# Cross attention: sums of weighted values packed into one PSUM bank, three banks for the exponentials' scores, row tiles in pairs

## What was changed

Each head's 9 columns of V (8 and a one) now stand in 18 columns, of which the other 9 are zero: on the left for the heads of groups 0 and 1, on the right for those of 2 and 3; the groups g and g+2 so add into the same columns of one bank, with 18 output rows of each column tile. The bank that this frees goes to `scores_two` in stages 1 to 3. Its matmuls alternate between the two row tiles, and it waits once for both. TensorE's order in a chunk becomes `scores_two(g)`, `scores_one(g)`, `values(g-1)`. The maxima of the first chunk for query block 1 go from the start of stage 1 to the end of stage 0. V's tiles and transfers double in size, its ones and its copy are done in two instructions each, and V's weight is loaded in two transfers with permuted columns.

```diff
+VW = 2 * (DK + 1)
...
+def v_slot(head):
+    return head % NP // 4 * NP + head // NP * 4 + head % 4
...
-        v_dram = nc.dram_tensor("v_scratch", [NCE + 4, KC, H * (DK + 1)], F32).ap()
+        v_dram = nc.dram_tensor("v_scratch", [NCE + 4, KC, H * VW], F32).ap()
...
-            oacc = sb("oacc", [P, NB, NG, QB], F32, cross)
+            oacc = sb("oacc", [P, NB, 2, QB], F32, cross)
...
-            S1, S2, AC = 0, 4, 6
+            S1, S2, AC = 0, 4, 7
             S1_START, P_START = 6, 6
...
+                def v_part(s, part):
+                    return vv[:, s, NP * VW * part:NP * VW * part + NP * VW].rearrange(
+                        "k (h c) -> k h c", c=VW)[:, :, (DK + 1) * part:(DK + 1) * part + DK + 1]
...
+                    nc.gpsimd.memset(vv[:, :, :], 0.0).then_inc(bias_cleared, 1)
...
                     def ones(s):
-                        nc.gpsimd.tensor_copy(vv[:, s, :, DK:DK + 1],
-                                              valid[:, s, :].unsqueeze(1).broadcast_to([KC, H, 1])
-                                              ).then_inc(ones_ready, 1)
+                        for part in range(2):
+                            last = nc.gpsimd.tensor_copy(v_part(s, part)[:, :, DK:DK + 1],
+                                                         valid[:, s, :].unsqueeze(1).broadcast_to([KC, NP, 1]))
+                        last.then_inc(ones_ready, 1)
...
-                        nc.gpsimd.tensor_copy(v_last[:, :, :], vv[:, s, :, :]).then_inc(v_copied, 1)
+                        nc.gpsimd.tensor_copy(v_last[:, :], vv[:, s, :]).then_inc(v_copied, 1)
...
-                    sp.dma_start(wv[:, :], a["WvT"]).then_inc(w_in, 16)
+                    for half in range(2):
+                        sp.dma_start(wv[:, :].rearrange("p (a h c) -> p a h c", a=2, h=2)[:, :, half, :],
+                                     a["WvT"][:, D // 2 * half:D // 2 * half + D // 2].rearrange(
+                                         "p (a c) -> p a c", a=2)).then_inc(w_in, 16)
...
                     close_stage(dve, own, 0)
+                    reduce_scores(dve, 1, 0, 1)
...
-                        nc.scalar.copy(vv[:, s, :, 0:DK], vbank(s).rearrange("k (h d) -> k h d", d=DK)
-                                       ).then_inc(v_ready, 1)
+                        for part in range(2):
+                            last = nc.scalar.copy(v_part(s, part)[:, :, 0:DK],
+                                                  vbank(s)[:, D // 2 * part:D // 2 * part + D // 2].rearrange(
+                                                      "k (h d) -> k h d", d=DK))
+                        last.then_inc(v_ready, 1)
...
+                    pe.wait_ge(copied, 1)
+                    pe.wait_ge(q_loaded, 16)
+                    for g in range(NG):
+                        scores_one(pe, 0, lambda r, pair: k_first[r, pair, :], g, 1)
...
+                v_two = sb("v_two", [KC, 2, H * VW], F32, ph)
...
-                def s2_banks(stage):
-                    return 2 if stage < NB else 4
-                def s2_bank(stage, i):
-                    return S2 + i % 2 if stage < NB else i % 4
+                def s2_bank(stage, g, b):
+                    if stage == NB:
+                        return 2 * (g % 2) + b
+                    return S2 + (1 + g % 2 if b else 0)
+                S2_START = 3
...
-                        def scores_two(c, k_tile, g, banks=range(2)):
-                            for b in banks:
-                                pe.wait_ge(z["s2_free"], c * 8 + (2 * g + b + 1))
-                                r = slice(ROWS * b, ROWS * b + ROWS)
-                                for jj in range(2):
-                                    bank = s2_bank(stage, 2 * g + b)
-                                    last = nc.tensor.matmul(ps[0:KC, bank, QB * jj:QB * jj + QB],
-                                                            k_tile(r, 2 * g + jj), q_all[r, 2 * g + jj, q2:q2 + QB],
-                                                            start=True, stop=True)
-                                last.then_inc(z["s2_ready"], 1)
+                        def scores_two(c, k_tile, g):
+                            pe.wait_ge(z["s2_free"], c * 8 + (2 * g + (1 if stage < NB else 0) + 1))
+                            for jj in range(2):
+                                for b in range(2):
+                                    r = slice(ROWS * b, ROWS * b + ROWS)
+                                    last = nc.tensor.matmul(
+                                        ps[0:KC, s2_bank(stage, g, b), QB * jj:QB * jj + QB],
+                                        k_tile(r, 2 * g + jj), q_all[r, 2 * g + jj, q2:q2 + QB],
+                                        start=True, stop=True)
+                                    if jj == 1:
+                                        last.then_inc(z["s2_ready"], 1)
                         def values(c, v_tile, g):
-                            pe.wait_ge(z["s2_free"], c * 8 + (2 * g + 2 + s2_banks(stage)))
+                            pe.wait_ge(z["s2_free"], c * 8 + (2 * g + 2 + S2_START))
                             for j in range(4):
+                                v = VW * v_slot(head_of(g, j // 2, j % 2))
                                 last = nc.tensor.matmul(
-                                    ps[32 * j:32 * j + DK + 1, AC + g // 2, QB * (g % 2):QB * (g % 2) + QB],
-                                    v_tile(head_of(g, j // 2, j % 2)), probs[:, g % 2, j, :], start=False, stop=True,
+                                    ps[32 * j:32 * j + VW, AC, QB * (g % 2):QB * (g % 2) + QB],
+                                    v_tile(slice(v, v + VW)), probs[:, g % 2, j, :], start=False, stop=True,
                                     skip_group_check=True, tile_position=(0, 32 * j))
                             last.then_inc(z["p_free"], 1)
...
-                        if stage == 1:
-                            for g in range(NG):
-                                scores_one(pe, 0, first, g, stage)
                         if two:
                             if stage > 1:
                                 pe.wait_ge(oacc_saved, stage - 1)
-                            for b in range(2):
-                                nc.tensor.matmul(ps[:, AC + b, :], zeros[:, 0:P], zeros[:, :], start=True, stop=True)
+                            nc.tensor.matmul(ps[:, AC, :], zeros[:, 0:P], zeros[:, :], start=True, stop=True)
...
                             for g in range(NG):
-                                if one and g == 1:
-                                    scores_one(pe, c + 1, k1, g, stage, heads=(0,))
-                                if two:
-                                    scores_two(c, k2, g, range(1 if g == 1 and one else 2))
-                                    if g > 1 or g and not one:
-                                        values(c, v2, g - 1)
+                                scores_two(c, k2, g)
                                 if one:
                                     if g == 0:
                                         pe.wait_ge(z[f"k_one_in{s}"], (c - s) * 8 + 16)
-                                    scores_one(pe, c + 1, k1, g, stage, heads=(1,) if g == 1 else range(2))
-                                if two and one and g == 1:
-                                    scores_two(c, k2, g, (1,))
+                                    scores_one(pe, c + 1, k1, g, stage)
+                                if g:
                                     values(c, v2, g - 1)
-                            if two:
-                                values(c, v2, NG - 1)
+                            values(c, v2, NG - 1)
                         each_chunk(pe, m, body)
                         if one:
                             transpose_maxima(pe, stage, n)
                         for g in range(NG + 1):
-                            if two and g < NG:
+                            if g < NG:
                                 scores_two(m, last_k, g)
-                            if two and g:
-                                values(m, lambda head: v_last[:, head, :], g - 1)
-                            if stage + 1 < NB and g < NG:
-                                scores_one(pe, 0, first, g, stage + 1)
+                                if stage + 1 < NB:
+                                    scores_one(pe, 0, first, g, stage + 1)
+                            if g:
+                                values(m, lambda cols: v_last[:, cols], g - 1)
...
-                        nc.scalar.copy(oacc[:, stage - 1, :, :].rearrange("p (b g) q -> p b (g q)", b=2),
-                                       ps[:, AC:AC + 2, :]).then_inc(oacc_saved, 1)
...
+                        if stage > 1:
+                            reduce_scores(dve, stage, 0, 1)
...
-                        for g in range(NG):
+                        for g in range(2):
```

(44 more changed lines are left out.)

## The computation

```python
# x: 1024 x 128, ctx: 6404 x 128, 16 heads of 8
q = heads(layernorm(x) @ Wq.T + bq); k = heads(ctx @ Wk.T + bk); v = heads(ctx @ Wv.T + bv)
scores = einsum('bhqd,bhkd->bhqk', q, k) / sqrt(8)
scores = where(mask == 0, -1e9, scores)
o = einsum('bhqk,bhkd->bhqd', softmax(scores), v)
x = x + tanh(g_xattn) * (o @ Wo.T + bo)
```

## Where the time went without the edit

| what | before |
| --- | --- |
| device time, median of 3 runs | 774.42 us (770.55 to 775.3) |
| the profiled execution's own time | 769.25 us |
| its span in the trace | 767.4 us |
| busy: TensorE, VectorE, ScalarE, GpSimd | 626.8, 474.3, 389.8, 291.5 us |
| stage 0 with setup, up to its last maxima | about 106 us |
| stages 1 to 3 (last parts of the maxima at 105.5 and 321.1 us) | 215.6 us |
| stage 4, up to the copy of its sums | 321.1 to 385.3 us |
| one maximum over a group (L274) | 160 times, mean 1206 ns |
| one exponential of 126x512 (L1009) | 320 times, mean 596 ns |
| ScalarE idle before L1009, most of it behind TensorE's L917 | 109.1 us |
| V chunk copied to SBUF in stage 0 (L663) | 11 times, median 266 ns |
| V chunk loaded from DRAM (L815) | 36 times, 70.9 KB |

### Its profile

The page is one execution under the profiler, slowest core; times in us unless marked ns, Lnnn a source line. Parts: engine busy times, 40 slices in busy tenths (PEclk is TensorE's granted clock), DMA queues, the critical chain, the costliest instruction groups (busy, mean ns, idle before and its releaser), DMA issues. The chain is left out here.

```text
span 767.4 us, 17017 instructions
## 1 busy us (share of the span) xinstructions
PE 626.8 (82%) x5276; PEld 386.0 (50%) x5276; DVE 474.3 (62%) x765; ACT 389.8 (51%) x913; POOL 291.5 (38%) x313
## 2 busy tenths in 40 slices
PE   3588827897999899777755979999998759999995
PEld 1355513443444344322244755555557638888884
DVE  5177757686688778400057687777773446666665
ACT  1354504675677577567711215656562235666662
POOL 3566639000000000000005364444442138888883
PEclk9799957899899999789996998999999769999999
DMA  5552218331332233022211000000000045555540
GB/s 116 135 163 71 73 40 214 93 92 33 94 93 62 68 104 106 17 58 53 76 36 33 1 0 1 1 1 1 1 1 1 1 164 165 174 187 174 169 136 27
DMA packets 49739, 58.29 MB, mean 76 GB/s; under 512 B 15168, under 2 KB 43530, under 8 KB 49690
## 3 DMA queue, kind: packets, MB, share of 16 engines
q1 hardware_dynamic: 47258, 54.15, 24.2%
q0 software_dynamic: 1952, 2.74, 1.6%
q10 hardware_dynamic: 480, 0.79, 0.3%
HBM read 51.43 MB, written 6.13 MB: 75 GB/s over the span
## 5 line engine op out<-in xcount | busy, mean ns | idle before, releaser
L274 DVE TENSOR_REDUCE mx<-ps 128x8 f32<-128x1008 f32 x160 | 189.5, 1206 | 73.1 <-PE ps L257 72.8
L1009 ACT ACTIVATE probs<-ps 126x512 f32<-126x512 f32 x320 | 171.8, 596 | 109.1 <-PE ps L917 107.3
L926 PE MATMUL ps<-probs,v_two 126*9 126x256 f32 x1152 | 93.1, 396 | 13.1 <-ACT probs L1009 13.1
L917 PE MATMUL ps<-q_all,k_two 64*126 64x256 bf16 x576 | 88.5, 301 | 13.5 <-DMA v_two<-v_scratch 6.3
L1715 POOL TENSOR_TENSOR scaled<-silu,c_rows 128x512 f32<-128x512 f32 x64 | 82.6, 1292 | 37.6 <-ACT silu L1678 19.0
L1380 POOL TENSOR_TENSOR pn<-pw,recips 128x1024 f32<-128x1024 f32 x32 | 60.6, 1892 | 64.3 <-DVE recips L1409 64.3
L1355 ACT ACTIVATE pw<-ps,neg_m 128x256 f32<-128x256 f32 x128 | 58.9, 472 | 48.4 <-DVE neg_m L1395 48.4
L244 POOL DMA_DIRECT2D q_all<-neg_p x12 | 6.5, 547 | 194.1 <-DVE neg_p L304 194.1
L917 PEld LDWEIGHTS ps<-q_all,k_two 64*126 64x126 bf16 x576 | 45.7, 137 | 63.9 <-issue 30.3
L1678 ACT ACTIVATE silu<-ps 128x512 f32<-128x512 f32 x64 | 38.3, 599 | 52.8 <-PE ps L1442 48.3
L1734 DVE TENSOR_TENSOR ps<-scaled,ps 128x512 f32<-128x512 f32 x64 | 44.5, 696 | 30.6 <-POOL scaled L1715 30.6
(11 more groups left out here) (236 smaller groups left out, 1115.1 us busy)
## 6 DMA issues: line engine op xcount, KB each, us to landing
c_rows<-expert_weight_scratch SPq DMA_DIRECT2D x32, 512.0 KB, 4.0
k_two<-k_scratch SPq DMA_DIRECT2D x36, 252.0 KB
k_one<-k_scratch SPq DMA_DIRECT2D x27, 252.0 KB, 2.7
w_raw<-in_W_up SPq DMA_DIRECT2D x32, 128.0 KB, 3.1
v_two<-v_scratch SPq DMA_DIRECT2D x36, 70.9 KB
k_scratch<-k_out SPq DMA_DIRECT2D x10, 252.0 KB, 2.1
w_raw<-in_W_down SPq DMA_DIRECT2D x32, 64.0 KB, 3.3
q_all<-q_scratch SPq DMA_DIRECT2D x1, 1536.0 KB, 8.9
```

The source lines that it names most:

```text
L274: nc.vector.tensor_reduce(mx[:, s, :, 2 * g:2 * g + 2, :].rearrange("p a n t -> p a (n t)"), ps[:, b:b + 2, 0:4 * KC].rearrange("p b (n k) ...
L917: last = nc.tensor.matmul(ps[0:KC, bank, QB * jj:QB * jj + QB], k_tile(r, 2 * g + jj), q_all[r, 2 * g + jj, q2:q2 + QB], start=True, stop= ...
L926: last = nc.tensor.matmul(ps[32 * j:32 * j + DK + 1, AC + g // 2, QB * (g % 2):QB * (g % 2) + QB], v_tile(head_of(g, j // 2, j % 2)), prob ...
L1009: nc.scalar.activation(probs[:, g % 2, 2 * b:2 * b + 2, :].rearrange("k h q -> k (h q)"), ps[0:KC, s2_bank(stage, 2 * g + b), :], ACT.Exp) ...
```

## Measured

Faster: a run takes 1.3% less time than it did.

| what | before | after |
| --- | --- | --- |
| device time, median | 773.18 us (4 runs, 770.55 to 775.3) | 762.9 us (4 runs, 759.8 to 765.82) |
| ratio to before | | 0.9867, 95% interval 0.9834 to 0.99 |
| span in the trace | 767.4 us | 759.4 us |
| ScalarE idle before the exponentials | 109.1 us | 104.5 us |

The account below looks back on a forecast made before the run. The chain of scores, exponentials and values in TensorE's order was taken to bound stages 1 to 3. From 774.4 us, less 13.5 and 4, plus 2.8 and 2, came 761.7 us; predicted 761.5 us, range 748 to 771.

Parts of the forecast that it names:

- The main cause: Stages 1 to 3: a third bank closes the gaps between exponentials inside a chunk, 0.5 us a chunk, 13.5 us.
- The count of 27: Stages 1 to 3: the number of chunks in each of which 0.5 us of inner gaps should close.
- The forecast's way to a slower end: Inner gaps only move to the chunk boundary, stage 0 loses 5 to 8 us: 780 us; slower by over 1%: 0.05.
- what the pairs are worth: Stages 1 to 3: pairing row tiles cuts a group's scores on TensorE from 0.61 us to 0.4 us.
- 4 us at the stages' ends: At each stage's end one bank instead of two is cleared and copied, about 1 us in four places.
- 2.8 us for the moved maxima: Block 1's first maxima, 4.55 us, now precede the meeting of all engines; a cost of about 2.8 us.
- 2 us for V's doubled work in stage 0: Stage 0: second copy of V, second ones and wider copy cost some 0.2 us a chunk, 2 us.
- The forecast's sum: Whole kernel: 774.4 - 13.5 - 4 + 2.8 + 2 = 761.7 us.
- 4.8 us of costs that didn't come: Expected losses: 2.8 us for block 1's moved maxima and 2 us for V's doubled work in stage 0.
- 0.7 us in stage 4: Stage 4: the forecast said it stays, ScalarE with its gap between chunks, and counted no change.

## Looking back

### Why the forecast of the time was right, and which of its steps were not

**The main cause, right in kind and size.** The forecast said that a third bank lets the next group's scores start while the second exponential runs, that the gaps before the exponentials inside a chunk close, and that this gives 0.5 us a chunk, 13.5 us in 27. A chunk went from 6.15 to 5.69 us, and its eight exponentials now run in one stretch of 4.49 us; 23 chunks gave 10.4 us. With the changed kernel made to wait for both exponentials, so that the third bank was of no use, the kernel took 795.7 us instead of 762.9 us and a chunk 7.17 us. With the other order of values and scores and the bank kept, a chunk took 5.74 us. So the bank carries the gain. That run takes the bank away from the new order; the old kernel had no such bank either, but waited for its two banks singly, so the bank is worth 0.45 us a chunk against the old kernel, and 1.48 us in the new order. No run has the new order with two banks waited for one by one, so how much of the 0.45 us needs the new order as well is told only by the run with the values ahead, which lost 0.05 us of it. The count of 27 was too high: each stage's first chunk and stage 1's waiting chunk didn't gain. The forecast's way to a slower end, that the inner gaps only move to the chunk boundary, didn't come: ScalarE's gap there is 1.07 or 1.31 us in turn, before and after.

The Trainium skill's page "PSUM — Partial Sum Buffer", section "PSUM bank collisions raise a hardware error", says that two engines must not touch one bank on the same partitions at once. By that rule the scores must wait until ScalarE has read the bank, which is the wait that the third bank takes away; no run here lets the two meet.

**Wrong: the scores' hold of TensorE, and what the pairs are worth.** The forecast read 0.61 us from the start of a group's scores to the start of the values as two row tiles run one after the other, and expected 0.4 us from pairs, since the maxima's scores take 0.23 us for half the columns. With the two tiles' matmuls issued one after the other the kernel took 762.2 us and the scores held TensorE 0.27 us, the same as with pairs. What the 0.61 us held is told by this line of the timeline of the kernel before:

```profile
246.93 1.08 ACT L1009 ACTIVATE probs<-ps 126x512 f32<-126x512 f32 x2 [0.31 <-PE ps L917]
```

The scores began at 247.81 us, and the second of these exponentials ended at 248.01 us; only then could the second bank be filled. The 0.61 us held the very wait that the third bank removes, so one gain was told as two. Where both banks were free, at the start of a chunk, the kernel before shows no such hold either:

```profile
143.10 0.43 PE L917 MATMUL ps<-q_all,k_two 64*126 64x256 bf16 x4
143.37 0.39 PE L257 MATMUL ps<-k_one,q_all 64*128 64x126 bf16 x8
```

The scores held TensorE 0.27 us (143.10 to 143.37). The other reading was off too: the maxima's scores are 8 matmuls of 126 columns and these are 4 of 256, so both have about the same number of columns, and 0.23 us pointed to 0.27 us and not to 0.4 us. The sum didn't suffer, since the forecast counted the gaps and not the matmuls.

**Wrong: 4 us at the stages' ends.** The copy of the sums fell from 1.01 us to 0.59 us and one bank is cleared instead of two, but the start of a stage isn't bound there. These are the rows of the changed kernel at the start of stage 3:

```profile
249.64 0.41 DVE L311 TENSOR_TENSOR neg_p<-neg_r,neg_p 16x256 bf16<-16x256 f32 x1
...
254.28 0.35 SPq L843 DMA_DIRECT2D v_two<-v_scratch  x1
...
254.55 0.59 ACT L1042 COPY oacc<-ps 128x512 f32<-128x512 f32 x1 [0.83 <-PE ps L957]
...
257.62 0.69 PE L945 MATMUL ps<-q_all,k_two 64*126 64x256 bf16 x4 [3.22 <-DMA v_two<-v_scratch]
```

The copy ended at 255.14 us, and the scores waited until 257.62 us for V. The chain is the last part of the maxima, its store by SyncE, then the loads of K for the maxima, K and V in SyncE's order. With K and V for the exponentials loaded first the scores came 1.6 us sooner after that part of the maxima, and the kernel took 759.1 us. The stretch between stages 1 and 2 grew by 0.3 us and that between 2 and 3 by 2.0 us, instead of shrinking.

A part of the 2.0 us is TensorE's clock. Windows over the first chunk of stage 3, before and then after (us; busy us of TensorE, its weight loads, VectorE, ScalarE and GpSimd, each with a count; then the granted clock, DMA share and GB/s):

```profile
260.40:266.80 6.40, 6.15 (x87) 3.15 (x88) 4.35 (x4) 4.34 (x8) 0.00 (x0) 1.00 0.31 93
```

```profile
257.60:265.40 7.80, 7.19 (x80) 3.67 (x80) 4.84 (x5) 4.34 (x8) 0.00 (x0) 0.61 0.14 49
```

Before, TensorE had stood idle 1.2 us ahead of the clearing of the banks, right behind which this chunk began, and the granted clock was 1.00, its 2.4 GHz level. Now its rows show it idle for 3.2 us (the clearing has only its weight load in the trace, at 255.19 us; the matmul behind it took 0.39 us in the variants where it is recorded), and it got a mean of 0.61, so mostly the 1.2 GHz level; the chunk's values took 1.06 us a group instead of 0.63 us, and the chunk 7.84 us (257.62 to 265.46) where the chunks after it take 5.56 or 5.80 us. The Trainium skill's page "TensorE: Matmul & The Clock Gate", section "HAM oscillation — how this bites in real kernels", says that a wait for a DMA between stretches of matmuls can put the next stretch at the low clock; this row of the changed kernel agrees. That the longer wait is the cause isn't shown, as the kernel before had the same low clock in its first chunk of stage 2, where TensorE had stood idle 1.21 us ahead of the clearing and 0.30 us behind it:

```profile
192.80:201.00 8.20, 7.89 (x80) 3.08 (x80) 4.30 (x4) 4.45 (x8) 0.00 (x0) 0.60 0.23 73
```

So both kernels ran partly at the low clock between stages 1 and 2 (the changed one at a mean of 0.76), where the stretch grew by 0.3 us alone.

**Wrong: 2.8 us for the moved maxima.** The forecast said that moving block 1's first maxima ahead of the meeting of all engines would put off stage 1. With them back in stage 1 the kernel took 763.96 us instead of 762.9 us, no difference that can be measured. The move does put off the first load of stage 1, from 112.2 to 113.0 us, but V's load goes out at 114.1 to 114.2 us in the kernel before, in the changed one and with the maxima back, since without the move SyncE's issue of the load before V's takes 1.1 us instead of 0.34 us. In stage 1 the maxima lie in the shadow of that load.

**Not in the chunks: 2 us for V's doubled work in stage 0.** The forecast put 0.2 us on each chunk of stage 0. The chunks mostly took 5.9 or 6.5 us in both kernels, and the last merge came at 102.73 us before and 102.83 us after. These two ends are equal by luck: the first merge came 1.8 us later after the change (45.84 to 47.61 us, and 46.7 to 48.4 us in six variants of the changed kernel), while the trace before holds one chunk of 8.12 us, during which the granted clock was 0.57 (64.4 to 68.4 us). What puts the first merge off is open.

**Missed: stage 1's wait grew by 2.9 us.** The third chunk of stage 1 waits for V's load, before and then after:

```profile
126.48 0.35 SPq L815 DMA_DIRECT2D v_two<-v_scratch  x1
...
136.19 0.80 PE L917 MATMUL ps<-q_all,k_two 64*126 64x256 bf16 x4 [5.51 <-DMA v_two<-v_scratch]
```

```profile
126.39 0.35 SPq L843 DMA_DIRECT2D v_two<-v_scratch  x1
...
138.19 0.68 PE L945 MATMUL ps<-q_all,k_two 64*126 64x256 bf16 x4 [7.54 <-DMA v_two<-v_scratch]
```

In that stretch GpSimd issues its own loads of later weights, and the DMA engines are full:

```profile
130.00:136.00 6.00, 0.63 (x8) 0.13 (x8) 0.56 (x2) 0.00 (x0) 4.70 (x9) 0.84 1.05 272
```

A DMA share of 1.05 with TensorE busy for 0.63 of 6 us: here the traffic sets the time. Of the 2.9 us, 1.0 us is only that the chunk before ended 1.0 us sooner, at 130.45 us instead of 131.44 us: what the faster chunk gained there was lost in the wait. The other 1.9 us are a later landing: the load went out 0.1 us sooner, but it was 11.80 us from the issue of V's load to the scores instead of 9.71 us. With half the bytes of V it was 10.31 us, and with all of them, in variants that changed something else, 11.43 to 11.77 us in the same order of loads and 10.92 us with K and V loaded first. So V's doubled bytes, to whose loads the forecast gave no price, carry the larger part of the 1.9 us, 1.1 to 1.5 us by these single traces. The kernel's time doesn't show it: 762.94 us with half the bytes.

So the time was met by one step that held and, by luck, by others that nearly cancel. The forecast's sum is 12.7 us less than before; the medians differ by 10.3 us and the two traces by 8.0 us. From the forecast's sum to that of the traces: 3.1 us less from the chunks, 6.3 us at the stages' ends (4 us of gain became 2.3 us of loss) and 2.9 us of a longer wait, against 4.8 us of costs that didn't come, 0.7 us in stage 4, 0.1 us up to stage 1, and 2.0 us behind. The last is where the kernel is nearly the same, and where traces of nearly identical kernels differ by more than that: from the last merge of stage 3 to the end it was 451.4 us before, 448.6 us with the changed kernel and 449.7 to 454.0 us in the six variants.

### What to carry to other kernels

When two engines hand banks to each other, count which release the next fill waits for: one more bank for only one of two readers let the fill overlap the second read, and took 0.45 us from each chunk. Before a hold of an engine is read as work, check in the same stretch whether another engine's instruction ends inside it; it may be the wait that the change removes. Once the loop is faster, the first loads of a stage decide: here a change of their order alone brought V's load of stage 3 forward by 1.0 us and the first scores by 1.6 us. A faster chunk in front of a wait for a load gives nothing: the wait grows by what the chunk gained.

### What was not expected of the hardware

Two row tiles' matmuls issued tile after tile (upper, upper, lower, lower) held TensorE as long as alternating ones, 0.27 us for four matmuls of 256 columns. The single records show that the tiles ran side by side in both: the four matmuls start at 237.858, 237.861, 238.017 and 238.020 us with alternating issue, and at 236.574, 236.581, 236.733 and 236.740 us with issue tile after tile. In the latter, the two that count up the semaphore of the scores are issued second and fourth, but start third and fourth in each of the 144 groups, so the lower tile's first matmul started ahead of the upper tile's second.

In the first chunk of a stage TensorE's granted clock was often low: 0.61 in the changed kernel's stage 3, 0.60 in stage 2 of the kernel before, 1.00 in its stage 3. The chunk at 0.61 took 7.84 us, the chunks behind it 5.56 or 5.80 us. What decides it isn't shown.
